# Local attention layers: feed-forward work moved between slots, statistics to the next slot's head

**Profiler page.** How to read it: one execution, slowest core, us unless ns; L and a number is a source line. 1 busy time by engine, 2 the same in 40 slices (tenths; PEclk the granted TensorE clock), 3 DMA queues, 4 the chain that set the end, 5 groups by cost and what they waited for, 6 DMA issues and landing times. The chain is left out here.

```text
span 1864.7 us, 34161 instructions
## 1 busy us (share of the span) xinstructions
PE 1533.5 (82%) x11044; PEld 955.8 (51%) x11044; DVE 1241.5 (67%) x3805; ACT 1113.7 (60%) x2617; POOL 441.7 (24%) x433
## 2 busy tenths in 40 slices
PE   4699999999899645777877877559999999999945
PEld 2355555555555323556655655435555555545434
DVE  4477777777777576766667776363577777777643
ACT  1367777777777303666666666116688787887511
POOL 1333333333333034434344343120000000000010
PEclk9699999999999867999999989675699999999977
DMA  1687787777777321111011100008799999999400
GB/s 53 162 197 189 182 200 194 185 195 188 191 189 195 89 86 28 24 23 23 17 24 27 23 18 13 17 7 283 263 325 326 306 325 308 322 328 306 163 13 23
DMA packets 152702, 281.09 MB, mean 151 GB/s; under 512 B 25824, under 2 KB 29008, under 8 KB 152400
## 3 DMA queue, kind: packets, MB, share of 16 engines
q1 hardware_dynamic: 152528, 278.91, 51.6%
HBM read 147.93 MB, written 121.37 MB: 144 GB/s over the span
## 5 line engine op out<-in xcount | busy, mean ns | idle before, releaser
L519 ACT ACTIVATE a_Pm<-a_Pm,a_nm 128x272 f32<-128x272 f32 (+3 forms) x512 | 266.7, 570 | 161.9 <-DVE a_nm L441 161.7
L441 DVE CUSTOM_DVE_ANT_0 a_Pm<-ps,a_mask 128x272 f32<-128x272 f32 (+3 forms) x512 | 237.4, 502 | 87.5 <-PE ps L358 86.0
L1669 DVE CUSTOM_DVE_ANT_0 r_Sx<-ps,r_Sx 128x512 f32<-128x512 f32 x256 | 166.6, 688 | 160.9 <-PE ps L1550 160.9
L1619 ACT COPY r_BD<-ps 128x320 f32<-128x320 f32 x512 | 192.7, 425 | 100.5 <-PE ps L1540 95.7
L1540 PE MATMUL ps<-r_R,r_qv 32*128 32x320 f32 x1024 | 237.2, 528 | 5.9 <-DVE r_qv L1659 5.2
L1550 PE MATMUL ps<-r_K,r_qu 32*128 32x256 f32 x1024 | 231.3, 454 | 3.8 <-DVE r_nb L1669 3.7
L358 PE MATMUL ps<-a_Kst,a_Qst 128*128 128x272 f32 (+4 forms) x640 | 202.6, 412 | 12.1 <-DMA a_Kst<-bounce 11.9
L1626 ACT ACTIVATE r_Sx<-r_Sx,r_nb 128x512 f32<-128x512 f32 x256 | 182.8, 715 | 23.3 <-DVE r_nb L1669 16.9
L358 PEld LDWEIGHTS ps<-a_Kst,a_Qst 128*128 128x128 f32 x640 | 113.7, 193 | 140.9 <-issue 65.7
L1560 PE MATMUL ps<-m_ident,r_Sx 128*128 128x128 f32 x1024 | 178.8, 301 | 0.5 <-DVE r_PT L1678 0.5
L1560 PEld LDWEIGHTS ps<-m_ident,r_Sx 128*128 128x128 f32 x1024 | 114.7, 148 | 111.8 <-issue 102.0
(11 more groups left out here) (201 smaller groups left out, 2743.5 us busy)
## 6 DMA issues: line engine op xcount, KB each, us to landing
spill<-r_BD SPq DMA_DIRECT2D x128, 640.0 KB, 4.4
r_Sx<-spill SPq DMA_DIRECT2D x128, 512.0 KB, 5.2
a_Kst<-bounce SPq DMA_DIRECT2D x128, 264.0 KB, 4.8
a_Qst<-bounce SPq DMA_DIRECT2D x128, 256.0 KB, 4.6
bounce<-a_kh SPq DMA_DIRECT2D x32, 264.0 KB, 3.4
bounce<-a_kl SPq DMA_DIRECT2D x32, 264.0 KB, 4.0
bounce<-a_qh SPq DMA_DIRECT2D x32, 256.0 KB, 5.6
bounce<-a_ql SPq DMA_DIRECT2D x32, 256.0 KB, 5.9
```

What stands on the lines that cost most here:

```text
L441: nc.vector.tensor_tensor_reduce(out=Pm[:, u % 2, qt, 0:w], in0=S[:, S_of[qt]:S_of[qt] + w], in1=mask[:, N + AV - w:N + AV], scale=-SCALE, ...
L519: nc.scalar.activation(row, row, ACT.Exp, scale=-1.0, bias=nm[:, u % 2, qt:qt + 1]).then_inc(exp_done, 1)
L1619: nc.scalar.copy(BD[:, m % BUFS, j, HW * half:HW * half + HW], ps[:, BDB[k % 3], 0:HW]).then_inc(bd_ev, 1)
L1669: nc.vector.tensor_tensor_reduce(out=row, in0=ps[:, AC + n % 2, :], in1=row, scale=-SCALE, scalar=-BIG, op0=ALU.add, op1=ALU.min, accum_ou ...
```

**Starting point.**

| what | value |
|---|---|
| median of 3 runs | 1870.71 us (1857.43 to 1870.76) |
| the profiled execution's own time | 1866.46 us |
| its span in the trace | 1864.7 us |
| TensorE matmul busy (PE) | 1533.5 us, 82% |
| VectorE busy (DVE) | 1241.5 us, 67% |
| ScalarE busy (ACT) | 1113.7 us, 60% |
| GpSimd busy (POOL) | 441.7 us, 24% |
| local layers, first to last squaring of a projection (start) | 714.0 to 1137.1 us |

**Reference program.**

```python
HEADS, DIM_HEAD, WINDOW, INNER, HID = 8, 64, 64, 512, 341
def _layer(x, wqkv, qs, ksc, wo, lg, lb, w1, b1, w2, b2):
    h = shift_token(x)                      # half of the features come from the token before
    q, k, v = jnp.split(h @ wqkv, 3, axis=-1)
    q = l2norm(q) * qs
    k = l2norm(k) * ksc
    q, k = rotary_xpos(q, k)
    o = local_attention(q, k, v)            # windows of 64, each with the window before it, masked softmax
    x = x + o @ wo
    h = shift_token(x)
    h = (h - h.mean(-1)) / sqrt(h.var(-1) + 1e-05) * lg + lb
    a, g = jnp.split(h @ w1 + b1, 2, axis=-1)
    x = x + (a * gelu(g)) @ w2 + b2
    return x
```

**Change tried.** Three things move. The statistics of a shifted item (`statistics`, and the power on GpSimd) go from the end of slot n to the head of slot n+1, so that `normalise` comes later in that slot, behind the rotation. `turn_h` and its evacuation `take_h` go from the head of an odd slot to behind the scores of the same slot, the up-projection from the odd slot to the next even one, with chunk 1 in bank `V` in place of `O1`, and the down-projection to the odd slot after it; there is one more slot in all. The two transposes of the weights of the attention (`turn_p`) are pulled apart: the first goes ahead of the output product, the second ahead of the scores.

```diff
 
     ITEMS = FL * TT
     PAIRS = ITEMS // 2
-    SLOTS = ITEMS + 8
+    SLOTS = ITEMS + 9
     wqkv, wo, w1, w2, b1, lgb, tab, band = (tt[k] for k in ("wqkv", "wo", "w1", "w2", "b1", "lgb", "tab", "band"))
     xb, hT, kT, Vb, Vs, HT, none = (tt[k] for k in ("xb", "hT", "kT", "Vb", "Vs", "HT", "none"))
     SQ = s.sb("SQ", [P, 2, 2 * FI])
...
     both = ps[:, Q:K + 1, :].rearrange("p a n -> p (a n)")
     heads = ps[:, O0:O1 + 1, 0:HP * FE].rearrange("p a (h e) -> p a h e", e=FE)
     has = lambda n: 0 <= n < ITEMS
-    up_pair = lambda n: (n - 5) // 2 if n % 2 and has(n - 5) else None
-    down_pair = lambda n: (n - 6) // 2 if n % 2 == 0 and has(n - 6) else None
-    pairs_before = lambda n: min(max((n - 4) // 2, 0), PAIRS)
-    ups_before = lambda n: HC * pairs_before(n)
-    downs_before = lambda n: min(max((n - 5) // 2, 0), PAIRS)
+    turn_pair = lambda n: (n - 5) // 2 if n % 2 and has(n - 5) else None
+    up_pair = lambda n: (n - 6) // 2 if n % 2 == 0 and has(n - 6) else None
+    down_pair = lambda n: (n - 7) // 2 if n % 2 and has(n - 7) else None
+    turns_before, ups_before, downs_before = (lambda n, k=k: min(max((n - k) // 2, 0), PAIRS) for k in (4, 5, 6))
+    UB = (O1, V, O1)
 
     with nc.Block() as block:
         @block.sync
...
             def turn_x(i):
                 if i.n >= 1:
                     pe.wait_ge(v_ev, i.n)
-                if pairs_before(i.n):
-                    pe.wait_ge(hn_ev, pairs_before(i.n))
+                if turns_before(i.n):
+                    pe.wait_ge(hn_ev, turns_before(i.n))
+                if ups_before(i.n):
+                    pe.wait_ge(h_done, HC * ups_before(i.n))
                 if i.l:
                     pe.wait_ge(r2_done, (i.n - TT) // 2 + 1)
                 nc.tensor.transpose(ps[:, V, 0:P], xb[:, i.x, :], c["ident"][:]).then_inc(x_tr, 1)
...
                     pe.wait_ge(on_done, n)
                     pe.wait_ge(resid_done, n)
                 if ups_before(slot + 1):
-                    pe.wait_ge(h_done, ups_before(slot + 1))
+                    pe.wait_ge(h_done, HC * ups_before(slot + 1))
                 if downs_before(slot + 1):
                     pe.wait_ge(r2_done, downs_before(slot + 1))
                 for h in range(FH):
...
 
             def up(p, k, n):
                 l = 2 * p // TT
-                pe.wait_ge(hn_ev, p + 1)
-                if has(n - 3):
-                    pe.wait_ge(on_done, n - 2)
-                if HC * p + k:
-                    pe.wait_ge(h_done, HC * p + k)
-                if p:
-                    pe.wait_ge(r2_done, p)
+                if k == 0:
+                    pe.wait_ge(hn_ev, p + 1)
+                    if has(n - 3):
+                        pe.wait_ge(on_done, n - 2)
+                    if p:
+                        pe.wait_ge(h_done, HC * p)
+                        pe.wait_ge(r2_done, p)
+                elif k == 1:
+                    pe.wait_ge(v_ev, min(n + 1, ITEMS))
+                else:
+                    pe.wait_ge(h_done, HC * p + 1)
                 for j in (1, 0):
-                    ins = nc.tensor.matmul(ps[:, O1, 2 * P * j:2 * P * j + 2 * P], w1[:, l, j, P * k:P * k + P], hT2[:, p % 2, :],
+                    ins = nc.tensor.matmul(ps[:, UB[k], 2 * P * j:2 * P * j + 2 * P], w1[:, l, j, P * k:P * k + P], hT2[:, p % 2, :],
                                            start=True, stop=True)
                 ins.then_inc(up_ready, 1)
 
...
 
             turn_x(items[0])
             for n in range(SLOTS):
-                p, q = up_pair(n), down_pair(n)
+                h, p, q = turn_pair(n), up_pair(n), down_pair(n)
                 if has(n):
                     project(items[n])
-                if p is not None:
-                    turn_h(p, n)
                 if has(n - 3):
                     turn_out(items[n - 3])
                 if has(n - 1):
                     turn_qk(items[n - 1])
                 if p is not None:
                     up(p, 0, n)
+                    up(p, 1, n)
                 if q is not None:
                     down(q, n)
+                if has(n - 2):
+                    turn_p(items[n - 2], 0)
                 if has(n - 3):
                     out_product(items[n - 3])
                 if p is not None:
-                    up(p, 1, n)
+                    up(p, 2, n)
                 if has(n - 2):
-                    turn_p(items[n - 2], 0)
-                if p is not None:
-                    up(p, 2, n)
+                    turn_p(items[n - 2], 1)
                 if has(n - 1):
                     scores(items[n - 1])
-                if has(n - 2):
-                    turn_p(items[n - 2], 1)
+                if h is not None:
+                    turn_h(h, n)
                 if has(n + 1):
                     turn_x(items[n + 1])
                 if has(n - 2):
...
                 act.wait_ge(up_ready, m + 1)
                 if m >= 2:
                     act.wait_ge(h_done, m - 1)
-                nc.scalar.activation(G[:, k % 2, :], ps[:, O1, 2 * P:4 * P], ACT.Gelu, bias=b1[:, l, 1, k:k + 1]).then_inc(gelu_done, 1)
+                nc.scalar.activation(G[:, k % 2, :], ps[:, UB[k], 2 * P:4 * P], ACT.Gelu, bias=b1[:, l, 1, k:k + 1]).then_inc(gelu_done, 1)
 
             take_x(items[0])
             for n in range(SLOTS):
-                p = up_pair(n)
+                h, p = turn_pair(n), up_pair(n)
                 if has(n):
                     square(items[n])
                     take_v(items[n])
-                if p is not None:
-                    take_h(p)
                 if has(n - 3):
                     take_out(items[n - 3])
                 if has(n - 1):
...
                     gelu(p, 2)
                 if has(n - 2):
                     take_p(items[n - 2], 1)
+                if h is not None:
+                    take_h(h)
                 if has(n + 1):
                     take_x(items[n + 1])
                 if has(n - 1):
...
 
             for n in range(SLOTS):
                 q = down_pair(n)
+                if has(n - 4):
+                    inverse_deviation(items[n - 4])
                 if has(n):
                     add(items[n])
                     inverse_norms(items[n])
                 if q is not None and q >= PAIRS // 2:
                     last_deviation(q)
-                if has(n - 3):
-                    inverse_deviation(items[n - 3])
 
         @block.vector
         def _(v):
...
                 v.wait_ge(gelu_done, m + 1)
                 if p >= 2:
                     v.wait_ge(y2_ready, p - 1)
-                nc.vector.scalar_tensor_tensor(HT[0:r, p % 2, k, :], ps[0:r, O1, 0:2 * P], b1[0:r, l, 0, k:k + 1], G[0:r, k % 2, :],
+                nc.vector.scalar_tensor_tensor(HT[0:r, p % 2, k, :], ps[0:r, UB[k], 0:2 * P], b1[0:r, l, 0, k:k + 1], G[0:r, k % 2, :],
                                                ALU.add, ALU.mult).then_inc(h_done, 1)
 
             def pair_of(tensor, p):
...
                 if has(n - 1):
                     scale_keys(items[n - 1])
                 if has(n - 4):
-                    normalise(items[n - 4])
+                    statistics(items[n - 4])
+                if last is not None and last >= PAIRS // 2:
+                    last_residual(last)
                 if has(n):
                     rope(items[n])
+                    square_sums(items[n])
+                if has(n - 4):
+                    normalise(items[n - 4])
                 if p is not None:
                     gate(p, 0)
                 if q is not None:
                     residual2(q)
-                if has(n):
-                    square_sums(items[n])
                 if has(n - 3):
                     residual(items[n - 3])
                 if p is not None:
                     gate(p, 1)
-                if p is not None:
                     gate(p, 2)
                 if has(n - 1):
                     mask(items[n - 1])
                 if q is not None and q >= PAIRS // 2:
                     last_statistics(q)
-                if has(n - 3):
-                    statistics(items[n - 3])
-                if last is not None and last >= PAIRS // 2:
-                    last_residual(last)
             v.wait_ge(fin_done, PAIRS // 2)
     clear(nc, [*names, *vs_in, *hs_in])
```

**Outcome.** Faster: a run takes 3.4% less time than it did.

The changed kernel takes 1799.88 us (median of 4 runs, 1795.42 to 1811.3) against 1864.76 us for the kernel before (median of 4, 1857.43 to 1870.76). The ratio is 0.966, with a 95% interval from 0.962 to 0.970: 64.9 us less.

What follows compares the result with a forecast made beforehand. The prediction took the long slot as a chain of TensorE waits, not work: 4.3 + 0.8 = 5.1 us a pair, 82 us over 16 pairs; 82 - 22 - 3 = 57 us less, about 1814 us, range 1785 to 1848 us.

Steps and rivals of the forecast that it cites:

- the two waits that it was built on: TensorE in the long slot waits for normalised rows, 28.7 us, and for gates before two later up-projection chunks, 32.1 us.
- the forecast's own deductions: Taken off the local layers' 82 us gain: 22 us for waits that come up instead, 3 us for one more slot.
- two chunks can follow one another and only the third waits for a gate: Up-projection: the first two chunks run in two banks, the third waits with other work between; no separate size.
- nearly all of the 4.3 us a pair goes: Local layers: TensorE's waits for normalised rows and gates, 4.3 us a pair, nearly all hidden by the change.
- the transpose has a whole rotation ahead of it: Transpose of the normalised rows: a rotation ahead of it hides TensorE's wait for those rows, 28.7 us in 14 pairs.
- allowance of 22 us for new waits: Local layers: about 1.4 us a pair for the third chunk's gate, squaring behind exponentials, and values behind the late transpose.
- wait of 22.0 us for the shifted rows: VectorE's statistics wait 22.0 us for shifted rows to land; hidden when statistics come a slot's tail later; no separate gain.
- 3 us were added for the extra slot: Local layers: the one more slot that the change needs was counted as 3 us against the gain.
- The cold matmuls: Up-projection: a chunk's four matmuls take 1.92 in place of 1.10 us after the first wait; 0.8 us a pair can go.
- The strongest way to the other side: Even slot takes over 17.4 us, odd keeps over 11.4 us; about 1890 us; slower by over 1% had chance 0.04.

**Why the prediction was right, and which of its terms were not.**

**The time.** 1814 us was forecast, with 1785 to 1848 us as the range, and 1799.9 us measured, 64.9 us less than before. The direction and the size were right. That the sum came out so near is in part luck: of the two waits that it was built on, 60.8 us, only 23.0 went, the forecast's own deductions covered part of what stayed, and gains that it had no term for made up for the rest. In the words below, the gate is VectorE's product of a chunk with its gelu, and the sums of squares are VectorE's reduction and small scaling for the norms of queries and keys.

**The main cause is the second PSUM bank for chunk 1 of the up-projection.** Put into the kernel before alone, it takes 28.1 us off (1834.3 us), and TensorE's wait for a gate in the local layers falls from 32.1 to 3.3 us. Taken out of the changed kernel, with the chunks spread between the other work again, the kernel takes 1850.6 us: 53 of the 65 us are gone. The cycle itself says the same: a pair of slots takes 28.8 us before, 26.3 us with the bank alone, 26.0 us in the changed kernel, and 28.9 us in the changed kernel without the bank. The forecast had this mechanism, that two chunks can follow one another and only the third waits for a gate, but it put the bank and the move of the up-projection into one sum, without a price for either. The move by a slot gave 14.5 us on top of the bank and the pulled-apart transposes. Putting the transposes back alone in the changed kernel cost 8.5 us between the medians and 6.3 us by the layers, little more than the runs of one kernel spread; the forecast had no term for them.

**That nearly all of the 4.3 us a pair goes was wrong for the changed kernel.** The forecast added the waits of TensorE for the normalised rows (28.7 us in 14 pairs) and for a gate (32.1 us) and took nearly all of both away. In the changed kernel 13.9 and 23.9 us of them are left, 2.7 us of the 4.3 us a pair. The step that failed is the one that the transpose has a whole rotation ahead of it: the forecast read the order of VectorE only for the statistics, and missed that the change also puts the sums of squares in front of the normalisation and the first gate. They hold both back: a reduction of 1.21 us, and a scaling of 1.31 us that took 0.68 us on average in its old place, and 0.17 us at the least. With the sums alone put back behind the first gate the kernel takes 1764.0 us, 36 us less than the changed one; the two waits are 6.2 and 1.7 us then, so the mechanism of the forecast does hold where the gate comes early. No run separates the reduction from the slow scaling. An estimate from the timelines: in most pairs the gate starts 4.15 us behind the start of the first two chunks in the changed kernel, and 3.10 us with the sums put back, when the gelu is ready. The scaling's excess over 0.17 us is 1.14 us, enough for the whole of these 1.05 us.

**The allowance of 22 us for new waits was too small.** It was 1.4 us a pair, for the third chunk's gate, the squaring behind the exponentials and the values behind the late transpose; 0.84 us and half as much again, from which it was taken, is 1.26 us. The third chunk's gate alone kept 1.7 us a pair, held back by the sums, which cost 33.5 us by the differences to before. Behind the late transpose a wait came up as well: the transpose of the next item, which stands ahead of the values, waits 0.7 us in 12 pairs, 8.4 us in all, until ScalarE has emptied the bank. Against it the values' own wait for the residual fell from 15.8 to 2.3 us, and their wait for the weights' evacuation from 7.7 to 0.5 us, gains that the forecast had no term for.

**The statistics.** The forecast noted that their wait of 22.0 us for the shifted rows would be hidden, without a price. It fell to 6.6 us. What that is worth hangs on the sums: put back to their old place in the changed kernel, the statistics change nothing that can be measured (1800.9 us). With the sums of squares in their old place the kernel takes 1804.1 us with the old statistics and 1764.0 us with those at the next slot's head, some 42 us by the differences to before and 33.6 us by the layers. With the new place VectorE waits 7.9 us in place of 38.3 us for the rows to land, and TensorE, whose transpose of the attention's output stands behind VectorE's division, 5.6 us in place of 32.4 us. So the change contains two parts of about the same size that work against each other, the statistics and the sums. Together they are worth nothing that the runs show: 9 us less by the differences to before, and 9 us more by the layers (426.5 us without both, 435.7 us with both).

**The extra slot and the end of the layers.** 3 us were added for the extra slot. From the last squaring to the last residual the profile shows 49.3 us after and 69.9 us before, 20.6 us less. With the second bank alone it was 63.9 us, and with the transposes and the move by a slot as well 56.8 us. Part of this gain was in the sum, which counted all 16 pairs, and the last of them run here: TensorE's wait for normalised rows fell from 10.2 to 2.7 us in this stretch. The rest had no term; TensorE's matmuls alone were busy 33.1 in place of 43.4 us, at a granted clock of 0.96 in place of 0.76. No run tells what the extra slot itself cost.

**The cold matmuls.** 0.8 us a pair were counted for the first chunk, whose four matmuls took 1.92 us after a wait of 2.25 us, at a granted clock of 0.62 from 909.2 to 913.2 us. In the changed kernel eight take 1.89 us, at 1.00 from 889.9 to 893.2 us. The 0.8 us were read from one pair; the first chunk took over 1.6 us in 7 of the 16 pairs before, and 1.03 us in 7. In sum the size came out: the chunks' matmuls (L969, now L975) are busy 14.8 us less, where 12.8 us were forecast, though part of that comes from running eight in one block. But the low clock partly moved to other matmuls. Those of the projection (L879, now L881) are busy 6.4 us more: in the pair shown its six took 4.04 us, at a granted clock of 0.51 from 885.2 to 888.6 us, where the kernel before had 2.84 us, at 1.00 from 893.5 to 896.3 us. And from the first to the last squaring all of TensorE's matmuls took 329.5 us after 333.3 us before, at a mean granted clock of 0.95 after 0.94. With the sums put back they took 315.5 us, at 0.99. Instructions, busy us, mean ns and idle us before, 700 to 1210 us, before and then after:

```profile
L879 PE MATMUL ps<-f_wqkv,f_hT 128*128 128x512 f32 x192 | 95.3, 634 | 2.2 <-ACT f_hT L1022 1.3 <-DVE f_R L1160 0.9
L969 PE MATMUL ps<-f_hT,f_w 128*128 128x256 f32 x192 | 64.3, 467 | 35.9 <-DVE f_HT L1227 33.0 <-issue 2.3 <-ACT f_hT L1042 0.7
```

```profile
L881 PE MATMUL ps<-f_wqkv,f_hT 128*128 128x512 f32 x192 | 101.7, 670 | 2.2 <-ACT f_hT L1027 1.3 <-DVE f_R L1165 0.9
L975 PE MATMUL ps<-f_hT,f_w 128*128 128x256 f32 x192 | 49.5, 395 | 25.1 <-DVE f_HT L1232 24.4 <-ACT f_hT L1047 0.7
```

**The strongest way to the other side** was that the even slot takes over the whole long chain and the odd one gets no shorter. The slots last 14.8 and 11.2 us on average, against 17.3 and 11.5 us; it did not come.

**What to carry to other kernels.**

A chain of chunks that share a buffer can be shortened by a second buffer for one of them, since then the first consumer runs while the next producer does; here that was the largest part, worth 28 us alone and up to 53 us with the rest. When a change also reorders an engine's queue, read what now stands ahead of each instruction that another engine waits for: an order that takes one wait away (for a landing) can put another (for a gate) in its place. Parts that meet on one queue are to be undone one at a time and also in pairs: the statistics looked worthless alone and gave about 42 us once the sums were out of the way. And a price read from one pair is to be checked over all of them: the cold chunk of 1.92 us was one of 7 in 16.

**What the runs showed of the hardware.**

**A small VectorE instruction held up by GpSimd, and counted as busy.** The scaling of 128x16 sums takes 0.17 us when GpSimd is idle, and 1.31 us in the changed kernel, where it starts at 893.97 and ends at 895.28 us; GpSimd's addition in SBUF runs from 892.89 to 895.24 us, so the scaling ends 0.04 us after it. In the changed kernel all 32 of them last 1.29 to 1.31 us. When the scaling starts while the addition runs, its length follows from the addition's end and not from its own work:

| kernel | start behind the addition's start, us | length, us | end behind the addition's end, us |
|---|---|---|---|
| changed kernel, all slots | 1.08 | 1.29 to 1.31 | 0.02 to 0.04 |
| kernel before, slots without an up-projection, from the seventh item on | 1.41 | 0.98 | 0.02 to 0.04 |
| sums put back, slots without an up-projection, from the eighth item on | 1.67 | 0.76 | 0.03 to 0.04 |
| kernel before, slots with an up-projection | 3.97 and more | 0.17 | the addition is over |

The profile shows that as VectorE's own work and not as idle time: DVE's busy time rose from 1241.5 to 1259.5 us with the same 3805 instructions, and the 32 scalings alone from 21.7 to 41.7 us.

The Trainium skill, in SBUF — State Buffer, section "Who interferes with whom", states that VectorE in a mode that uses two ports and GpSimd share a pair of SBUF ports, and that the one that comes second is blocked for the whole instruction of the first. By that rule a scaling in such a mode would end just behind the addition; the trace agrees, with the 0.04 us above, though no run shows the mode that it was in. The reduction ahead of it ran beside the same addition in its usual 1.21 us, and the same section says that `tensor_reduce` on this chip never contends.

**The granted clock in the stage behind.** The relative attention starts near a granted clock of 0.50 (1.2 of 2.4 GHz) for a while, and for how long differs from profile to profile, though its code is the same. The windows below are of the kernel before and then of the changed kernel; the columns are stretch, its length in us, busy us (and instructions) of PE, PEld, DVE, ACT and POOL, granted clock, DMA share, GB/s:

```profile
1260.00:1330.00 70.00, 69.26 (x304) 40.60 (x304) 28.91 (x71) 43.35 (x116) 0.00 (x0) 0.50 0.78 262
1330.00:1740.00 410.00, 407.51 (x3133) 209.84 (x3133) 301.13 (x747) 330.37 (x899) 3.02 (x3) 0.98 0.95 318
```

```profile
1210.00:1240.00 30.00, 29.26 (x120) 18.23 (x119) 6.27 (x18) 20.18 (x52) 0.00 (x0) 0.55 0.83 283
1240.00:1680.00 440.00, 437.51 (x3342) 227.72 (x3339) 323.95 (x801) 356.00 (x970) 3.02 (x3) 0.99 0.96 319
```

Ahead of the first window, from 1207 to 1255 us, TensorE was busy for 23.4 of 48 us at a mean clock of 0.71; then it is busy almost without a break for at least 70 us at 0.50 in one profile, and for some 30 us at 0.55 in the other. From the last residual to the last stage the two kernels and the eight others that were run take 568 to 587 us, and the clock goes with it: in the 80 us that begin 48 us behind the last residual it is 0.50 and 0.51 in the two longest (587.3 us with the bank alone, 583.4 us before), 0.64 with the bank and the transposes (576.6 us), and 0.77 to 0.84 in the six of 568 to 575 us. So the layers' own stretch is the better measure of a change in them.
